# A small reciprocal root of one batch moved from GpSimd to VectorE

## Chip, core and metric

The kernel runs on one core of one Trainium2 chip. The metric is the device time of one execution in microseconds (us); the time before is the median of three timed executions. Besides these there is one profiled execution, from which every row below comes. Engines are named as in the profile: PE is TensorE, PEld its weight loads, DVE is VectorE, ACT is ScalarE, POOL is GpSimd, SP is SyncE.

## The reference

One pre-normalised transformer block over 4 batches of 512 tokens with 128 channels. Cut to what matters:

```
x  = x + attention(layernorm(x))     # 16 heads of 8 channels, ALiBi, causal softmax
z  = layernorm(x)                    # the second normalisation
x  = x + ffn(z)                      # 8 experts 128 -> 256 -> 128, all summed, times one gate
layernorm(x) = (x - mean(x)) / sqrt(var(x) + 1e-5)      # over the 128 channels
logits = rms_norm(z @ gate_w.T + gate_b) * rms_w;  g = max(softmax(logits / 0.5))
```

The change touches only `1 / sqrt(var + 1e-5)` in the second normalisation.

## The kernel before, in words

Tokens lie on the 128 partitions, so a batch is 4 tiles of 128 by 128, and a statistic of a batch is 128 by 4 numbers. Attention goes in 4 sets of 4 heads for each batch, which gives 16 steps; a step has 16 places, 0 to 15. The same tables fix, for every place, which instructions PE and DVE issue: each engine executes its list strictly in that order. `STAGES` gives for each side stage its step within the batch, its place, and by how many batches it trails. A stage with `(0, p, 1)` runs for batch b - 1 at place p of the first step of batch b. `FIRST_PLAN`, `EARLY_PLAN` (steps up to the fourth after the first) and `LATER_PLAN` place the attention units.

Attention for the next step begins with eleven maximum units: PE multiplies into one of three banks called `v_ring` (line 836), DVE takes the row maximum out of it (`max_unit`, line 1219) and frees the bank. When all are done, PE transposes the maxima (`transpose_max`, line 843) and DVE writes them out in two parts (`take_max`, lines 1235 and 1236). The exponent units go through another ring, `a_ring`: PE at lines 858 and 870, ACT at line 629. The products with v are at line 892.

The first step of batch 1 (the step to which the change belongs, for batch 0) runs on DVE in this order: at place 7 `take_attention` (line 1262) adds the residual and takes the statistics of the result (lines 1110 and 1113); one maximum unit at place 7, one at 9, one at 10, one of four parts at 11; `take_max` at place 12; `normalise_z` at place 13 (line 1119), which waits for `z_rstd_ready`; `take_zT` at place 15 (lines 1102 and 1103). PE's order in the same step is: the maximum units, an exponent unit and the products with v at place 11, `transpose_max` and an exponent unit at 12, one more exponent unit at 14, `transpose_z` (line 929) at 15, and then in the next step `ffn1` of batch 0 (lines 775 to 777), which needs `zT`.

The root is `inverse_sqrt`, a first guess by integer arithmetic and three Newton iterations, each instruction of which waits for the one before it:

```
def z_rstd(b):                      # POOL, line 537: 2 + 3 * 4 = 14 instructions
def root_z(b):                      # DVE, line 1138: fused, 2 + 3 * 3 = 11 instructions
    dve.wait_ge(z_stats_ready, b + 1)
    inverse_sqrt(dve, settle, rstd2[:], mv2[:, :, 1], 1.0, EPS_LN, rt[:, 0, :], rt[:, 1, :], fused=True)
    dve.sem_inc(z_rstd_ready, 1)
```

Before the change POOL does it for batches 0, 1 and 2, at the end of its part of steps (1, 0), (2, 0) and (3, 0); DVE does it for the last batch only, in the tail behind the last step (line 1393), where DVE has no other work at hand.

Of the kernel before, what the change touches and what calls it, by code (L numbers as in the profile page):

```python
# [76 lines left out]

STAGES = {
    "y_low": (2, 14, 0), "y_high": (0, 4, 1), "y_norm": (0, 5, 1), "attention": (0, 7, 1),
    "z_norm": (0, 13, 1), "z": (0, 15, 1), "logits": (2, 4, 1), "route": (3, 4, 1), "gates": (3, 15, 1),  # L80
    "ffn": (1, 14, 2), "x_stats": (0, 15, -1), "x_norm": (1, 7, -1), "x": (1, 10, -1), "k": (1, 12, -1),
    "q": (1, 15, -1), "v": (1, 14, -1), "b2": (2, 15, 0),
}
# [23 lines left out]
def block_kernel(nc, x, w_attn, w_proj, w1, w2, columns, rows, consts, out):  # L107
# [24 lines left out]
    with ExitStack() as ctx:  # L132
        def sb(name, shape, dt=F32):
            return ctx.enter_context(nc.sbuf_tensor(name, shape, dt))
# [82 lines left out]
        z = sb("z", [P, TB, C])  # L217
# [272 lines left out]
        def _(pool):  # L490
            def split(src, hi, lo, done, step):

                pool.tensor_copy(hi, src).then_inc(done, 1)
                pool.wait_ge(done, step + 1)
                pool.tensor_tensor(lo, src, hi.bitcast(F32), ALU.subtract).then_inc(done, 1)

            def split_low(b, part):

                full, hi, lo, parts, loads, count = (
                    (k_full, k_hi, k_lo, k_split, k_low_loaded[0] + k_low_loaded[1], K_LOW_LOADS * b),  # L500
                    (q_full, q_hi, q_lo, q_split, [q_loaded], q_count(b)))[part]
                pool.wait_ge(parts, 2 * b + 1)
                if b >= 1:
                    for loaded in loads:
                        pool.wait_ge(loaded, count)
                pool.tensor_tensor(lo[:], full[:], hi[:].bitcast(F32), ALU.subtract).then_inc(parts, 1)
# [6 lines left out]
            def load_k_low(b, half):  # L513

                if b == 0:
                    pool.wait_ge(k_const, QUADS * (half + 1))
                else:

                    pool.wait_ge(e_filled, UNITS * (SETS * (b - 1) + 2 * half + 2))
                pool.wait_ge(k_split, 2 * b + 2)  # L520
                for q in range(QUADS):
                    send_k(pool, k_lo, half, 1, q, k_low_loaded[half][q])
# [9 lines left out]
            def x_rstd(b):  # L532
                pool.wait_ge(x_stats_ready, b + 1)
                inverse_sqrt(pool, settle, rstd1[:], mv1[:, :, 1], 1.0, EPS_LN, var[:, 0, :], var[:, 1, :])
                pool.sem_inc(x_rstd_ready, 1)

            def z_rstd(b):
                pool.wait_ge(z_stats_ready, b + 1)
                inverse_sqrt(pool, settle, rstd2[:], mv2[:, :, 1], 1.0, EPS_LN, var[:, 0, :], var[:, 1, :])
                pool.sem_inc(z_rstd_ready, 1)  # L540

            def mask_probs(n):

                pool.wait_ge(e_freed, UNITS * n + KIND_END[0])
                triangle = probs[:, n % 2, :, 0:P]
                pool.affine_select(out=triangle, in_=triangle, compare_op=ALU.is_ge, fill=0.0, base=0,  # L546
                                   pattern=[[0, QUADS], [1, P]], channel_multiplier=-1).then_inc(probs_masked, 1)

            def norm_logits(b):

                pool.wait_ge(square_ready, b + 1)
                inverse_sqrt(pool, settle, inverse_rms[:], mean_square[:], 1.0 / E, EPS_F32, var[:, 0, :], var[:, 1, :])
                settle(pool.tensor_tensor(lg2[:], lg[:], inverse_rms[:].unsqueeze(2).to_broadcast([P, TB, E]), ALU.mult))
                pool.tensor_tensor(lg[:], lg2[:], rms_rows.unsqueeze(1).to_broadcast([P, TB, E]),
                                   ALU.mult).then_inc(logits_normed, 1)
# [21 lines left out]
            def residual(b):  # L577
                pool.wait_ge(xres_loaded, 16 * (b + 1))
                if b >= 1:
                    pool.wait_ge(x2_ready, b)  # L580
                pool.tensor_tensor(xb_res[:], x_res[:], b_proj_rows.unsqueeze(1).to_broadcast([P, TB, C]),
                                   ALU.add).then_inc(xb_ready, 1)

            for b in range(B):
                for s in range(SETS):
                    if b == 0 and s == 0:
                        pool.wait_ge(w1_loaded, 16)
                        split(w1_sb[:], w1_hi[:], w1_lo[:], w1_split, 0)
                        pool.wait_ge(rows_loaded, 32)
                        split(gate_sb, gate_parts[:, 0:E], gate_parts[:, E:2 * E], w1_split, 2)  # L590
                    if s == 0 and b >= 1:
                        load_k_low(b, 1)
                    if s == 1 and 1 <= b < B - 1:
                        x_rstd(b + 1)
                    if s == 2 and b + 1 < B:
                        split_low(b + 1, 1)
                        load_k_low(b + 1, 0)
                    mask_probs(SETS * b + s)
                    if s == 2 and b >= 1:
                        norm_logits(b - 1)  # L600
                    if s == 0 and b >= 1:
                        z_rstd(b - 1)
                    if s == 1 and b + 1 < B:
                        split_low(b + 1, 0)
                    if s == 2:
                        residual(b)
# [478 lines left out]
        def _(dve):  # L1085
# [3 lines left out]
            def v_bank():  # L1089

                uses[0] += 1
                dve.wait_ge(v_filled, uses[0])
                return v_ring[(uses[0] - 1) % V_BANKS]

            def settle(ins):

                steps[0] += 1
                ins.then_inc(dve_step, 1)
                dve.wait_ge(dve_step, steps[0])
# [38 lines left out]
            def root_z(b):  # L1138
# [4 lines that stand above are left out]
# [109 lines left out]
            def take_yT(b):  # L1252
                bank_ = v_bank()
                settle(dve.tensor_copy(yT[:], bank_[:]))
                dve.sem_inc(v_freed, 1)
                dve.sem_inc(yT_ready, 1)

            def take_attention(b):

                bank_ = v_bank()  # L1260
                dve.wait_ge(xb_ready, b + 1)
                settle(dve.tensor_tensor(x2[b % 2][:], bank_[:].rearrange("p (n c) -> p n c", n=TB), xb_res[:], ALU.add))
                dve.sem_inc(v_freed, 1)
                dve.sem_inc(x2_ready, 1)
                statistics(x2[b % 2], stats2, mv2, z_stats_ready)
# [60 lines left out]
            def side(b, s, k):  # L1326

                for stage, of in due(STAGES, b, s, k, B):
                    if stage == "y_low":
                        take_y(of, 0)  # L1330
                    if stage == "y_high":
                        take_y(of, 1)
                    if stage == "y_norm":
                        take_yT(of)
                    if stage == "attention":
                        take_attention(of)
                    if stage == "z_norm":
                        normalise_z(of)
                    if stage == "z":
                        take_zT(of)  # L1340
                    if stage == "logits":
                        take_logits(of)
                    if stage == "route":
                        route(of)
                    if stage == "gates":
                        take_gates(of)
                    if stage == "ffn":
                        take_ffn(of)
                    if stage == "b2" and of == 0:
                        dve.tensor_reduce(b2_sum[:], b2_cols, AX.X, ALU.add).then_inc(b2_ready, 1)  # L1350
                    if stage == "x_stats":
                        take_x(of)
                    if stage == "x_norm":
                        normalise_x(of)
                    if stage == "x":
                        take_xT(of)
                    if stage == "q":
                        take_q(of)
                    if stage == "k":
                        take_k(of)  # L1360
                    if stage == "v":
                        take_v(of)
# [117 lines left out]
```

## Time and profile before

| | us |
|---|---|
| median of three runs | 305.56 |
| lowest and highest | 305.35, 305.57 |
| the profiled execution | 304.81 |
| its span | 303.1 |
| PE busy | 285.4 (94%) |
| DVE busy | 205.6 (68%) |
| ACT busy | 187.8 (62%) |
| POOL busy | 90.1 (30%) |

The span runs from the first to the last instruction of the profiled execution; the execution's own time is 1.7 us longer. Busy times are of the span. Matmuls are pipelined, so their records overlap. The granted clock of PE, averaged over the span, is 0.994 of full speed.

### The profile page before, as it was taken

The numbers are of one execution on the slowest core, as the hardware profiler recorded it, in microseconds if no ns is written. First come the engines' busy times: TensorE is split into PE (matmuls) and PEld (weight loads), VectorE is DVE, ScalarE is ACT, GpSimd is POOL, SyncE is SP. The second block draws the span as 40 slices with busy tenths as digits, with TensorE's granted clock in tenths as the row PEclk, the third lists the DMA queues.
The fourth block names the chain that finished last, engine by engine and source line by source line (L and its number), as shares of the span: only waits on it lengthen the run. The fifth ranks groups of instructions, "written<-read, shape, count | busy, mean of one in ns | idle before, by whom it ended". The sixth has DMA issues, their size and how long they took to land.

```text
span 303.1 us, 5329 instructions
## 1 busy us (share of the span) xinstructions
PE 285.4 (94%) x1671; PEld 181.7 (60%) x1672; DVE 205.6 (68%) x829; ACT 187.8 (62%) x292; POOL 90.1 (30%) x213
## 2 busy tenths in 40 slices
PE   7887989999879999999999999999999999998995
PEld 2533654664557675757576667666566664656882
DVE  5788787887868684646768784648776831267882
ACT  6780625764467396857486396857396887535443
POOL 1459203602322155020430264020400241700070
PEclk9998999999999999999999999999999999999999
DMA  6541060401200041013000150011001000000101
GB/s 186 187 128 44 2 208 4 135 27 42 83 4 0 3 121 49 2 24 99 1 5 0 43 160 3 2 42 50 0 3 39 1 4 0 0 3 0 35 0 35
DMA packets 12827, 13.47 MB, mean 44 GB/s; under 512 B 2240, under 2 KB 9280, under 8 KB 12544
## 3 DMA queue, kind: packets, MB, share of 16 engines
q1 hardware_dynamic: 11660, 11.95, 12.7%
q0 software_dynamic: 1024, 1.05, 1.7%
q8 instruction: 13, 0.21, 0.3%
q10 hardware_dynamic: 116, 0.14, 0.2%
q14 instruction: 14, 0.11, 0.1%
HBM read 5.40 MB, written 1.05 MB: 21 GB/s over the span
## 4 chain that ended last, share of the span: by engine, by line
PE 69%; DVE 20%; issue 4%; POOL 3%; ACT 2%; ACTq 1%; DVEq 1%; POOLq 0%
DVE unused L1219 12%; PE ffn_bank L960 11%; PE v_ring L836 9%; PE pv_bank L892 8%; PE a_ring L858 8%; PE a_ring L775 6%; PE a_ring L777 5%; PE a_ring L776 5%; PE a_ring L870 2%; PE ffn_bank L783 2%; PE ffn_bank L973 1%; DVE z L1119 1%; PE v_ring L843 1%; PE ffn_bank L974 1%; PE ffn_bank L975 1%
## 5 line engine op out<-in xcount | busy, mean ns | idle before, releaser
L1219 DVE CUSTOM_DVE_ANT_0 unused<-v_ring,cst 128x256 bf16<-128x256 f32 (+3 forms) x256 | 111.7, 487 | 42.7 <-PE v_ring L836 37.6
L629 ACT ACTIVATE probs<-a_ring 128x512 f32<-128x512 f32 x160 | 87.2, 599 | 66.5 <-PE a_ring L870 41.4
L836 PE MATMUL v_ring<-k_stack,q_stack 128*128 128x512 f32 (+1 forms) x176 | 81.1, 490 | 3.6 <-DVE row_max L1219 1.8
L858 PE MATMUL a_ring<-q_stack,k_stack 128*128 128x512 f32 (+3 forms) x256 | 63.4, 329 | 0.3 <-ACT probs L629 0.3
L647 ACT ACTIVATE hidden<-a_ring,cols_sb 128x512 f32<-128x512 f32 x64 | 43.2, 688 | 29.3 <-PE a_ring L777 29.1
L858 PEld LDWEIGHTS a_ring<-q_stack,k_stack 128*128 128x128 f32 x256 | 45.2, 192 | 13.1 <-issue 5.5
L960 PE MATMUL ffn_bank<-hidden,w_sb 128*128 128x512 f32 x100 | 51.3, 598 | 0.0
L836 PEld LDWEIGHTS v_ring<-k_stack,q_stack 128*128 128x128 f32 x176 | 33.0, 193 | 23.7 <-issue 10.8
L892 PE MATMUL pv_bank<-probs,v_ones 128*32 128x256 f32 (+3 forms) x512 | 42.1, 440 | 0.0
L546 POOL TENSOR_SCALAR_AFFINE_SELECT probs<-probs 128x512 f32<-128x512 f32 x16 | 10.1, 632 | 101.2 <-ACT probs L629 101.2
L775 PE MATMUL a_ring<-zT_hi,w_hi 128*128 128x512 f32 x64 | 28.3, 443 | 0.8 <-DVEq L1105 0.8
L870 PE MATMUL a_ring<-score_mask,ident_bf 128*128 128x256 bf16 x96 | 27.1, 283 | 0.0
L777 PE MATMUL a_ring<-zT_hi,w_lo 128*128 128x512 f32 x64 | 25.2, 394 | 0.0
L776 PE MATMUL a_ring<-zT_lo,w_hi 128*128 128x512 f32 x64 | 25.1, 393 | 0.0
L353 POOL DMA_DIRECT2D k_stack<-k_lo x32 | 18.1, 567 | 20.4 <-PE a_ring L870 15.6
L892 PEld LDWEIGHTS pv_bank<-probs,v_ones 128*32 128x32 f32 x512 | 12.4, 109 | 15.9 <-issue 13.8
L1219 DVE DVE_READ_ACCUMULATOR2_ANT row_max<- 128x1 f32 x256 | 21.3, 83 | 0.0
L960 PEld LDWEIGHTS ffn_bank<-hidden,w_sb 128*128 128x128 f32 x100 | 16.9, 192 | 3.0 <-issue 1.0
L775 PEld LDWEIGHTS a_ring<-zT_hi,w_hi 128*128 128x128 f32 x64 | 12.0, 188 | 9.1 <-issue 4.4
L647 ACT ACT_TABLE_LOAD x12 | 15.4, 1283 | 0.2
L629 ACT ACT_TABLE_LOAD x11 | 14.1, 1283 | 0.2
L777 PEld LDWEIGHTS a_ring<-zT_hi,w_lo 128*128 128x128 f32 x64 | 12.0, 187 | 2.9
(137 smaller groups left out, 348.1 us busy)
## 6 DMA issues: line engine op xcount, KB each, us to landing
k_stack<-k_hi SPq DMA_DIRECT2D x60, 32.0 KB
q_stack<-q_hi SPq DMA_DIRECT2D x6, 256.0 KB
hidden<-w SPq DMA_DIRECT2D x1, 1024.0 KB, 8.5
k_stack<-k_lo POOLq DMA_DIRECT2D x32, 32.0 KB, 2.2
x_res<-x SPq DMA_DIRECT2D x4, 256.0 KB, 2.9
w_sb<-w SPq DMA_DIRECT2D x1, 1024.0 KB, 5.7
x_in<-x SPq DMA_DIRECT2D x3, 256.0 KB, 3.1
q_stack<-q_lo SPq DMA_DIRECT2D x3, 256.0 KB
```

The source lines that it names most:

```text
L353: queue.dma_start(k_stack[ROW_Q * q + g::ROW_D, 2 * half:2 * half + 2, q, :].bitcast(F32), part[rows:rows + QR // 2, :].bitcast(F32)).then ...
L629: act.activation(probs[:, n % 2, quads[0]:quads[-1] + 1, KIND_AT[kind]:KIND_AT[kind] + cols], a_bank()[:, 0:len(quads) * cols].rearrange(" ...
L647: act.activation(hidden[:, n % HB, :], a_bank()[:], ACT.Gelu, bias=b1_cols[:, m:m + 1]).then_inc(g_freed, 1)
L775: pe.matmul(dst, lhs[0], rhs[0], start=True, stop=False)
L776: pe.matmul(dst, lhs[0], rhs[1], start=False, stop=False)
L777: return pe.matmul(dst, lhs[1], rhs[0], start=False, stop=True)
L836: pe.matmul(dst, q_stack[b % 2][:, s, n * P:(n + 1) * P], k_stack[:, s, quads[0]:quads[-1] + 1, 0:cols], start=True, stop=True).then_inc(v ...
L858: last = pe.matmul(dst[:, at:at + P * (TB - j)], k_stack[:, s, q, j * P:(j + 1) * P], q_stack[b % 2][:, s, j * P:T], start=(at == 0), stop ...
L870: pe.matmul(diagonal, ident_bf[:], score_mask[:].unsqueeze(1).to_broadcast([P, blocks, P]), start=False, stop=True, skip_group_check=True) ...
L892: last = pe.matmul(pv_bank[QR * q:QR * (q + 1), j * P:T], v_ones[b % 2][:, j, s, q, :], probs[:, n % 2, q, at:at + cols], start=(s % 2 == ...
L960: pe.matmul(ffn_bank[:], w2_sb[:, m, :], hidden[:, n % HB, :], start=(m == 0), stop=(m == NT - 1)).then_inc(ffn2_done, 1)
L1219: ins = dve.tensor_tensor_reduce(unused[:, (uses[0] - 1) % V_BANKS, at:at + cols], bank_[:, at:at + cols], cst[:, C_MASK + T - cols:C_MASK ...
```

## The change

The root of batch 0 is taken by `root_z(0)` on DVE, as a new stage `z_root` at place 9 of the first step of batch 1, ahead of the maximum unit of that place. POOL's call for that batch goes; those of batches 1 and 2, and DVE's of batch 3, stay.

```
 STAGES = {
-    "z_norm": (0, 13, 1), "z": (0, 15, 1), ...
+    "z_root": (0, 9, 1), "z_norm": (0, 13, 1), "z": (0, 15, 1), ...

 # POOL
-                    if s == 0 and b >= 1:
+                    if s == 0 and b >= 2:
                         z_rstd(b - 1)

 # DVE, side()
+                    if stage == "z_root" and of == 0:
+                        root_z(of)
                     if stage == "z_norm":
                         normalise_z(of)
```

## Rows read from the trace of the kernel before

**Rows 1.** The page: busy by engine, and the granted clock in 40 slices.
```profile
PE 285.4 (94%) x1671; PEld 181.7 (60%) x1672; DVE 205.6 (68%) x829; ACT 187.8 (62%) x292; POOL 90.1 (30%) x213
PEclk9998999999999999999999999999999999999999
```
**Rows 2.** Who waited for whom on PE, 90 to 256 us: total, times, longest.
```profile
PE v_ring L929 <- DVE z L1119: 0.4, 2, 0.2
PE a_ring L858 <- ACT probs L629: 0.3, 1, 0.3
```
**Rows 3.** The chain of waits around the root: start, us, what.
```profile
79.51 0.39 DVE mv L1113 x4
...
79.99 0.20 POOL var L368
...
83.61 0.21 POOL rstd L379
```
**Rows 4.** Timeline of DVE: start, us, what, [idle before it and its releaser].
```profile
79.81 0.66 DVE L1219 CUSTOM_DVE_ANT_0 unused<-v_ring,cst 128x512 bf16<-128x512 f32 x1
80.39 0.55 DVE L1219 CUSTOM_DVE_ANT_0 unused<-v_ring,cst 128x384 bf16<-128x384 f32 x1
...
82.40 0.08 DVE L1219 DVE_READ_ACCUMULATOR2_ANT row_max<- 128x1 f32 x1
82.91 0.28 DVE L1235 TENSOR_SCALAR m_hi<-v_ring 16x128 fp32r<-16x128 f32 x1 [0.43 <-PE v_ring L843]
83.23 0.28 DVE L1236 SCALAR_TENSOR_TENSOR m_lo<-v_ring,m_hi 16x128 fp32r<-16x128 f32 x1
83.98 1.11 DVE L1119 TENSOR_SCALAR z<-x,mv,rstd 128x128 f32<-128x128 f32 x4 [0.47 <-POOLq L540]
```
**Rows 5.** Timeline of DVE elsewhere: last batch's root, gates and maxima, 132 to 134.
```profile
267.23 0.17 DVE L368 TENSOR_SCALAR rt<-mv 128x4 f32<-128x4 f32 x1
...
269.21 0.16 DVE L374 SCALAR_TENSOR_TENSOR rstd<-rt,rstd 128x4 f32<-128x4 f32 x1
269.60 1.11 DVE L1119 TENSOR_SCALAR z<-x,mv,rstd 128x128 f32<-128x128 f32 x4 [0.23 <-DVEq L1142]
...
132.13 0.19 DVE L1296 TENSOR_REDUCE rt<-lge 128x4 f32<-128x32 f32 x1 [0.24 <-DVE m_lo L1236]
...
132.98 0.16 DVE L1300 TENSOR_TENSOR gate<-rt 128x4 f32<-128x4 f32 x1
133.18 0.69 DVE L1219 CUSTOM_DVE_ANT_0 unused<-v_ring,cst 128x512 bf16<-128x512 f32 x1
```
**Rows 6.** Timeline of PE in the same stretch.
```profile
82.60 0.28 PE L843 MATMUL v_ring<-cst,row_max 128*16 128x128 f32 x1 [0.22 <-DVEq L1227]
...
83.32 0.28 PE L870 MATMUL a_ring<-score_mask,ident_bf 128*128 128x256 bf16 x1
85.15 0.66 PE L929 MATMUL v_ring<-cst,z 128*128 128x128 f32 x4 [1.55 <-DVE z L1119]
...
87.57 0.51 PE L775 MATMUL a_ring<-zT_hi,w_hi 128*128 128x512 f32 x1
```
**Rows 7.** Stretches: length, PE PEld DVE ACT POOL busy (x), PEclk, DMA, GB/s.
```profile
24.00:26.00 2.00, 1.10 (x7) 0.47 (x4) 1.57 (x13) 0.00 (x0) 1.94 (x4) 1.00 0.23 52
26.00:28.00 2.00, 1.30 (x4) 0.37 (x2) 1.68 (x7) 0.00 (x0) 1.91 (x2) 0.95 0.21 45
28.00:30.00 2.00, 2.00 (x5) 1.30 (x5) 1.74 (x8) 0.38 (x1) 2.00 (x1) 0.50 0.04 10
30.00:32.00 2.00, 2.00 (x10) 1.69 (x9) 1.48 (x5) 1.78 (x4) 1.71 (x3) 0.70 0.00 0
80.00:84.00 4.00, 2.85 (x19) 1.46 (x19) 3.07 (x19) 1.32 (x3) 2.75 (x14) 1.00 0.00 0
84.00:88.00 4.00, 2.85 (x32) 1.70 (x33) 2.90 (x9) 1.64 (x2) 0.00 (x0) 1.00 0.03 8
```
**Rows 8.** The chain of waits at the kernel's start: PE's idle products.
```profile
1.52 6.91 PE ffn_bank L783 x18
```

More of the change, by code:

```diff
@@ L79 @@
     "y_low": (2, 14, 0), "y_high": (0, 4, 1), "y_norm": (0, 5, 1), "attention": (0, 7, 1),
-    "z_norm": (0, 13, 1), "z": (0, 15, 1), "logits": (2, 4, 1), "route": (3, 4, 1), "gates": (3, 15, 1),
+    "z_root": (0, 9, 1), "z_norm": (0, 13, 1), "z": (0, 15, 1), "logits": (2, 4, 1), "route": (3, 4, 1), "gates": (3, 15, 1),
     "ffn": (1, 14, 2), "x_stats": (0, 15, -1), "x_norm": (1, 7, -1), "x": (1, 10, -1), "k": (1, 12, -1),
```

## The prediction, made before the result was known

> **What bounds the kernel now.** I read the page first: PE is busy for 94% of the span and no other engine for more than 68% [rows 1]. A busy share is an average, so I asked next what PE waits for. Between 90 and 256 us only two groups of waits are of PE itself, 0.4 and 0.3 us [rows 2]: over more than half of the span PE runs its list with no slack, so whatever reaches PE late at 90 us ends the kernel that much later, with at most 0.7 us to be made up. At places ahead of 90 us it does wait, and the change lies in one of them.
>
> The chain of waits shows which: the statistics of the second normalisation end at 79.90, POOL takes the root from 79.99 to 83.82, and the normalisation of z follows on DVE at 83.98 [rows 3, 4]. PE has then been idle for 1.55 us in front of its transposes of z at 85.15 [rows 6]. Looked at so, POOL's 3.83 us look like the thing to shorten. But the chain names only the last arrival. The timeline of DVE shows what it did meanwhile: four maximum units until 82.48, then the two parts of the maxima, the second one ending at 83.51 [rows 4]. The usual gap behind such an instruction is 0.24 us [rows 5], so DVE couldn't have begun z before 83.75 even with a root that cost nothing. POOL's root is late by 83.98 - 83.75 = 0.23 us, and this is all that its removal can give. Two chains of nearly the same length meet at z, and the change takes its 3.8 us off one and lays its new work on the other.
>
> **POOL's part.** Its 14 instructions for batch 0 go. What it gives: 0.23 us at z at most. POOL isn't otherwise waited for here, and it has been busy for 30% of the span [rows 1], so nothing else comes earlier.
>
> **DVE's part.** It gains 11 small instructions. The price is in the last batch's root, the same instructions: the first starts at 267.23, the last ends at 269.21 + 0.16 = 269.37, so 2.14 us, about 0.2 each [rows 5]. What follows can start 0.04 us later, as a maximum unit does behind the last of the gates (133.14 to 133.18), or 0.23 us later, as z did in the last batch, where it waited for the root's own semaphore [rows 5]. At its front, the maximum units overlap by 0.08 us (79.81 + 0.66 = 80.47 against a start at 80.39 [rows 4]), which the root may cost too. So DVE's list grows by 2.18 us at least and by 2.14 + 0.23 + 0.08 = 2.45 at most; I take 2.25, since a maximum unit follows whose operands are long ready, as behind the gates.
>
> What is queued behind it: the maximum units of places 9, 10 and 11, the two parts of the maxima, z. PE's three multiplications for these units are not held up, since the bank of the last of them comes free with the unit ahead of the root. But the transpose of the maxima is, and it stands in PE's list ahead of two exponent units: it started at 82.60 having waited for DVE [rows 6], and will start at about 84.85. There is no cover on DVE: its only idle time between 80.39 and 83.51 is the 0.43 us ahead of the first part of the maxima [rows 4], and this is a wait for PE's transpose, which itself waits for DVE's last maximum. So it moves along and absorbs nothing. z starts at 83.75 + 2.25 = 86.00 in place of 83.98: **2.0 us late**, between 1.9 and 2.2. The maxima's transfers from SP start 2.25 us later as well; the exponents that need them come only after the feed-forward tiles of the next step, so this costs nothing. ACT's exponents of this step move with PE's and are followed by a wait.
>
> Behind z all is one chain: transposes on PE, the split on DVE, the first feed-forward product at 87.57 [rows 6], now at 89.6. From there PE is full. The 2.0 us go to the end.
>
> **The clock of PE.** The delay also changes PE's idle time. With the numbers above PE has nothing from 82.38 (82.60 - 0.22) to 84.85, then works for 1.0 us (82.60 to 83.60 before [rows 6]), then waits until z is there, 87.15: 1.0 us of work in 4.8. Before, PE was busy for 5.7 of the 8 us from 80 to 88, and the clock stayed at 1.00 [rows 7]; now it will be 3.7. The trace has one fall: the clock went to 0.50, which is 1.2 instead of 2.4 GHz, at 27.8 (0.95 over the 2 us to 28), after PE had been busy for 2.2 of 3.8 us. It came back at about 31.2, as 0.70 over 30 to 32 leaves 1.2 us at half speed, so it lasted 3.4 us with PE busy all through [rows 7]. The stretch to come is emptier than that one, so I count on a fall, somewhere between 85 and 88.
>
> Its price is half of the time that PE works at the low level. If it comes at the beginning, at 84.9, and lasts 3.4 us, only 1.1 us of it is behind 87.15, and it costs 0.6 us. Where all of the 3.4 is worked it costs 1.7. The upper bound comes from the start: 18 idle products take 6.91 us there [rows 8]. A product of 512 columns takes 0.21 us at 2.4 GHz and 0.43 at 1.2, so about 14 of them, 6 us, ran at the low level although PE did nothing but multiply: that would cost up to 2.9 us. (The granted clock is given as 1.00 for that stretch in the page; the durations say otherwise, so I take it as a bound and no more.) I take **1.8 us**, the 1.7 of a stay like the one seen and a little for a longer one.
>
> The Trainium skill, "TensorE: Matmul & The Clock Gate", Part 1, says that the half rate is the default and that activity is what releases it. By that rule the emptier stretch should fall too; with a fall the sum is 3.8 us, without one 2.0. That the trace shows a single fall, behind a stretch with little work, agrees with it.
>
> **The sum.** 2.0 + 1.8 = 3.8 us. The profiled execution took 304.81 us, its span plus 1.7, so the changed kernel's would be 308.6 with a span of 306.9. The median shown is 0.75 above the profiled one; added to the median the same sum gives 305.56 + 3.8 = 309.4.
>
> **Rivals.** *The clock holds.* Then only the delay of z is left: 305.56 + 2.0 = 307.6. For it: only one fall is there to judge from, and from 80 to 88 PE has already waited for 2.3 us without one [rows 7]. Against it: the idle time there nearly doubles.
>
> *DVE's instructions are cheaper behind maximum units than in the tail.* The three roots that DVE takes before have nothing beside them, and here a price of 0.07 each would give 0.8 us for the root, z at 84.55 and 306.1 in all. Against it: the gates, between a maxima pair and a maximum unit, are spaced at 0.2 us too (132.98 to 133.18 [rows 5]). The Trainium skill, "VectorE: DVE Perf Modes", section on the TRN2 errata, gives 58 cycles plus the elements for an operation within SBUF, about 0.065 us for one of these as an estimate; the rows' 0.2 us decides.
>
> *The other side: PE's wait for z disappears.* If DVE could do z right behind the root, at about 82.8, the 1.55 us that PE waits at 85.15 would go: 304.0. It would need DVE to hold z ahead of the remaining maxima, or PE to reach z's transposes without the maxima's transpose. Both lists are in fixed order, with z at place 13 and the maxima at 9 to 12, and PE's transposes of z behind the maxima's [rows 4, 6]. The point from which it decides is DVE idle time of more than 2.25 us between 80.4 and 83.75; there is 0.43 and none of it free. Without any such idle time the gain ends at the 0.23 us.
>
> **How the numbers follow.** The clock falls: 0.70, with times from 305.56 + 1.9 + 0.6 = 308.1 to 305.56 + 2.2 + 2.9 = 310.7. The clock holds: 0.22, from 307.3 to 307.8. Cheap instructions: 0.02. The other side: 0.03, and 0.03 for no effect, a wait later in the kernel that takes it all up. The range leaves out the last three, and the corner in which the longest stay at the low clock meets the longest root: 307.3 to 310.5. A measurement of this kernel can tell about 0.2% or 0.6 us from no change. Slower by more: 0.94; within: 0.03; faster: 0.03.
>
> **What would show it.** In the timeline of DVE: eleven small instructions from about 80.4, the maxima's first part at about 85.2, z at 86.0 with no releaser on POOL. On PE: the transpose of the maxima at 84.85 after 2.5 us of idle time, the transposes of z at 87.15 after 1.3, the first feed-forward product near 89.6 or later. The granted clock between 84 and 92 decides between the first two cases; with a fall the products of v and the first feed-forward products take double their time. It would be wrong in its first step if z starts before 85.9, and wrong as a whole if PE's waits beyond 90 us shrink by what z lost.

## The result, and the profile after

| | before | after |
|---|---|---|
| median of 6 | 305.46 us | 308.89 us |
| lowest and highest | 304.07, 305.69 | 308.61, 310.08 |
| profiled execution | 304.81 | 308.61 |
| its span | 303.1 | 306.8 |

The ratio of after to before is 1.0121, with a 95% interval of 1.0094 to 1.0149: the kernel is 3.4 us slower. Forecast were 309.4 and, for the profiled execution, 308.6 with a span of 306.9. The sum came out nearly exact, but not all of its terms did, as will be seen.

The page after: busy time by engine and the granted clock, to be held against [rows 1].

```profile
PE 286.4 (93%) x1672; PEld 181.8 (59%) x1672; DVE 207.2 (68%) x840; ACT 187.6 (61%) x292; POOL 88.0 (29%) x199
PEclk9999999999959999999999999999999999999999
```

DVE has 11 instructions more, POOL 14 fewer; both totals move by about 2 us and tell nothing of the 3.7 us that the span grew. What has moved is in the last line: the dip of the clock at the beginning of the kernel is gone, and a deeper one stands in the twelfth slice, where the change is.

The chain of waits of the changed kernel around z, against [rows 3]:

```profile
78.67 0.38 DVE mv L1113 x4
...
81.52 0.17 DVE rstd L374
...
85.31 1.12 DVE z L1119 x4
...
86.48 1.11 PE v_ring L929 x4
...
88.34 2.72 PE pv_bank L892 x24
91.06 0.57 PE a_ring L775
```

POOL has left the chain, as was meant. Between the root and z the chain now runs through DVE's maxima, and z starts 85.31 - 78.67 = 6.64 us behind the start of the aggregate, against 83.98 - 79.51 = 4.47 before [rows 3]: 2.17 us later. The two rows on PE at the end say that there is more: the transposes take 1.11 us in place of 0.66 [rows 6], and the 24 products with v 2.72 us. In the timeline of PE in the kernel before these products have this row:

```profile
86.14 1.50 PE L892 MATMUL pv_bank<-probs,v_ones 128*32 128x384 f32 x24
```

The timeline of DVE, against [rows 4]:

```profile
79.55 0.08 DVE L1219 DVE_READ_ACCUMULATOR2_ANT row_max<- 128x1 f32 x1
79.55 0.17 DVE L368 TENSOR_SCALAR rt<-mv 128x4 f32<-128x4 f32 x1
...
81.52 0.16 DVE L374 SCALAR_TENSOR_TENSOR rstd<-rt,rstd 128x4 f32<-128x4 f32 x1
81.87 0.56 DVE L1219 CUSTOM_DVE_ANT_0 unused<-v_ring,cst 128x384 bf16<-128x384 f32 x1 [0.19 <-DVE rstd L374]
...
84.39 0.28 DVE L1235 TENSOR_SCALAR m_hi<-v_ring 16x128 fp32r<-16x128 f32 x1 [0.43 <-PE v_ring L843]
84.71 0.28 DVE L1236 SCALAR_TENSOR_TENSOR m_lo<-v_ring,m_hi 16x128 fp32r<-16x128 f32 x1
85.31 1.11 DVE L1119 TENSOR_SCALAR z<-x,mv,rstd 128x128 f32<-128x128 f32 x4 [0.33 <-DVE m_lo L1236]
```

The root takes 81.68 - 79.55 = 2.13 us, and 0.19 us pass until the maximum unit behind it. In the kernel before this unit starts 80.39 - 79.51 = 0.88 us behind the aggregate [rows 3, 4], where the root starts now (79.55 - 78.67 = 0.88). It now starts 81.87 - 78.67 = 3.20 us behind it, 2.32 us later. The 0.43 us of idle time ahead of the first part of the maxima has moved along with its full length. z is held by the maxima's second part, not by POOL.

The timeline of PE, against [rows 6]:

```profile
80.47 1.07 PE L892 MATMUL pv_bank<-probs,v_ones 128*32 128x512 f32 x8
84.08 0.28 PE L843 MATMUL v_ring<-cst,row_max 128*16 128x128 f32 x1 [2.55 <-DVEq L1227]
...
85.04 0.44 PE L870 MATMUL a_ring<-score_mask,ident_bf 128*128 128x256 bf16 x1
86.48 1.11 PE L929 MATMUL v_ring<-cst,z 128*128 128x128 f32 x4 [1.01 <-DVE z L1119]
...
88.27 2.79 PE L892 MATMUL pv_bank<-probs,v_ones 128*32 128x384 f32 x24
90.99 0.64 PE L775 MATMUL a_ring<-zT_hi,w_hi 128*128 128x512 f32 x1
```

The stretches, with the columns of [rows 7] (the granted clock is the third from the end), against [rows 7]:

```profile
24.00:28.00 4.00, 2.38 (x9) 0.86 (x7) 3.25 (x19) 0.00 (x0) 3.86 (x5) 1.00 0.23 52
28.00:32.00 4.00, 3.68 (x19) 2.64 (x18) 3.94 (x16) 2.62 (x6) 3.92 (x4) 1.00 0.03 6
80.00:84.00 4.00, 1.53 (x12) 0.44 (x10) 3.50 (x23) 0.60 (x1) 0.00 (x0) 1.00 0.00 0
84.00:88.00 4.00, 2.91 (x13) 2.21 (x13) 2.04 (x7) 2.48 (x3) 0.00 (x0) 0.56 0.03 8
88.00:92.00 4.00, 4.00 (x30) 1.88 (x29) 3.33 (x14) 0.00 (x0) 0.92 (x5) 0.58 0.00 0
```

PE waits 2.55 us for the maxima and 1.01 us for z. Within this the granted clock falls to 0.50, the lower of its two levels, 1.2 instead of 2.4 GHz. Over 84 to 88 the mean is 0.56, so 3.5 us of it are low, and over 88 to 92 it is 0.58, so 3.4 us: about 6.8 us in one piece, from 84.5 to 91.3. From 86.48 to 91.3 PE is busy throughout at half speed; half of these 4.8 us, 2.4 us, is what the low clock costs by this reading, since the work in front of 86.48 is followed by a wait. By the first feed-forward product the delay has grown to (90.99 - 78.67) - (87.57 - 79.51) = 4.26 us. Behind it nothing is made up: PE's own waits from 92 to 260 us are still only the two kinds of [rows 2].

The same stretches from 24 to 32 us show what isn't in the forecast. In the profile of before the clock fell there [rows 7]; in that of after it holds at 1.00, with the same work (2.38 us busy of 4 against 1.10 + 1.30 = 2.40). The second parts of the first two sets of maxima, the first two rows in the kernel before and the last two in the changed one, show what this is worth:

```profile
26.22 0.28 DVE L1236 SCALAR_TENSOR_TENSOR m_lo<-v_ring,m_hi 16x128 fp32r<-16x128 f32 x1
35.23 0.28 DVE L1236 SCALAR_TENSOR_TENSOR m_lo<-v_ring,m_hi 16x128 fp32r<-16x128 f32 x1
...
26.26 0.28 DVE L1236 SCALAR_TENSOR_TENSOR m_lo<-v_ring,m_hi 16x128 fp32r<-16x128 f32 x1
34.38 0.28 DVE L1236 SCALAR_TENSOR_TENSOR m_lo<-v_ring,m_hi 16x128 fp32r<-16x128 f32 x1
```

They are 9.01 us apart with the fall and 8.12 without. The whole chain is therefore 79.51 - 78.67 = 0.84 us ahead when it comes to the changed place. The accounts of the two profiled executions close as follows: 2.17 for z, 0.84 to the other side, and the rest of 306.8 - 303.1 = 3.7, which is 2.4 us, for the low clock near z, as much as the 4.8 us at half speed give.

### The profile page after: what moved, and what is told of

It reads as the page before. It is cut to its first block, busy times and chain, and to the rows that moved or that the text cites. A ratio compares the mean times of both kernels' runs of the same rounds, so it can differ in the third digit from the quotient of the medians.

```text
span 306.8 us, 5327 instructions
## 1 busy us (share of the span) xinstructions
PE 286.4 (93%) x1672; PEld 181.8 (59%) x1672; DVE 207.2 (68%) x840; ACT 187.6 (61%) x292; POOL 88.0 (29%) x199
## 4 chain that ended last, share of the span: by engine, by line
PE 66%; DVE 22%; issue 4%; POOL 2%; ACT 2%; DMA 2%; ACTq 1%; DVEq 1%; POOLq 0%
DVE unused L1219 13%; PE ffn_bank L960 11%; PE pv_bank L892 9%; PE v_ring L836 8%; PE a_ring L858 8%; PE a_ring L775 6%; PE a_ring L777 5%; PE a_ring L776 5%; PE a_ring L870 2%; PE v_ring L843 1%; PE ffn_bank L973 1%; PE ffn_bank L975 1%; PE ffn_bank L974 1%; PE v_ring L921 1%; DVE z L1119 1%
## 5 line engine op out<-in xcount | busy, mean ns | idle before, releaser
L892 PE MATMUL pv_bank<-probs,v_ones 128*32 128x256 f32 (+3 forms) x512 | 43.4, 451 | 0.0
L546 POOL TENSOR_SCALAR_AFFINE_SELECT probs<-probs 128x512 f32<-128x512 f32 x16 | 10.2, 635 | 102.0 <-ACT probs L629 102.0
```

The lines of the kernel that those rows point to most:

```text
L892: last = pe.matmul(pv_bank[QR * q:QR * (q + 1), j * P:T], v_ones[b % 2][:, j, s, q, :], probs[:, n % 2, q, at:at + cols], start=(s % 2 == ...
```

## The experiments

Executions of one kernel differ here in how often the clock falls, so each time is read together with the mean granted clock of its execution. A mean of 0.989 over 307 us stands for 0.011 x 2 x 307 = 6.8 us at the low level.

**The clock's part: idle products in PE's waits.** The changed kernel, with multiplications whose result nobody reads, issued where PE only waits:

```
+                        if (b, s) == (1, 0):          # PE, ahead of place k's work
+                            idle_units({11: 4, 12: 10, 15: 5}.get(k, 0))
```

> The changed kernel with idle products on PE (four ahead of place 11, ten ahead of the maxima's transpose, five ahead of z's transposes), which only fill time in which it waits. Theory A, the loss is 2.0 to 2.2 us of a later z and about 2.3 us at the low clock: the granted clock stays at 1.00 from 80 to 96 us and the time falls to about 306.5 to 307.6, that is 1.3 to 2.3 under the changed kernel. Theory B, the loss is all in the lists of DVE and PE and the clock costs nothing where PE has slack: the time stays at 308.9 within 0.4.

Measured: a median of 307.77 us (306.77 to 308.83), ratio to before 1.0089 (1.0064 to 1.0114). That is 1.1 us under the changed kernel and a little over the upper edge of what was expected. In the profile the clock held from 80 to 96 us, but in all but one of the executions the mean clock was 0.993 or 0.994: they had one other fall of 3.4 us, in the profile at 28.7 us. The one with 0.998 took 306.77. So the clock near z is worth something, and a second fall, 50 us earlier, blurs all comparisons. The kernel before with the same kind of products:

> The kernel before with four idle products ahead of place 11 and six ahead of z's transposes. Theory A: the kernel before keeps its clock in this stretch anyway, so its time stays within 0.3 us of 305.5; if it falls in some of its executions, the longer ones get shorter. Theory B: the same time, since the products lie within waits.

Measured: 304.83 us (304.09 to 305.72), ratio 0.9986 (0.9965 to 1.0006), not to be told from no change. Its times stand in groups: those with a clock of 0.997 or more took 304.1 to 305.1 us, those with 0.989 to 0.993 took 305.4 to 305.7. The median lies below the band expected, since 7 of its 12 executions are in the faster group, against 5 of 23 of the kernel before beside them. In its profile the clock fell near 11 us and near 28 us and held from 80 to 100 us, so the products, which come at 80 us and later, are not seen to prevent any fall; why the groups differ in size was not found.

**The fall at 28 us.** Products in the waits from 24 to 28 us only, in the kernel before:

```
-            idle_units(2)
+            idle_units(5)
             transpose_max(0, 0)
 ...
                         max_unit(*unit)               # set 1, before the first step
+                        idle_units(1)
```

> The kernel before, with idle products on PE in the waits from 24 to 28 us only: three more ahead of the first maxima's transpose, one behind each of the next four maximum units. Theory E, the executions of the kernel before with a mean granted clock of 0.991 to 0.994 (305.5 us) against those at 1.000 (304.2) differ by one fall of the clock at about 28 us: with the products the clock holds there, all executions are at 0.997 or more and the median falls by 0.8 to 1.3 us, to about 304.3 to 304.7. Theory F, the 1.3 us are something else: the two groups of times stay, with the median near 305.5.

Measured: 304.42 us (304.11 to 306.12) beside 305.59 of the kernel before, ratio 0.9965 (0.9942 to 0.9989). Ten of twelve executions had a clock of 0.997 or more, where all had been expected to. The stretches of its profile, to be held against [rows 7]:

```profile
24.00:28.00 4.00, 3.54 (x15) 1.52 (x15) 3.25 (x19) 0.00 (x0) 3.85 (x5) 1.00 0.24 53
28.00:32.00 4.00, 3.72 (x18) 2.55 (x19) 3.95 (x17) 2.36 (x5) 3.92 (x3) 1.00 0.01 4
```

PE does more work and the kernel is 1.2 us faster. Theory E holds in the main: the kernel before loses about that much to one fall of the clock, in most of its executions, though not in all. In the three kernels that have these products, this one and the two of the next part, 33 of 36 executions had a clock of 0.997 or more, against 14 of 68 of the kernel before beside the experiments.

**Both places at once, before and after.** With the clock held throughout, what remains is the change's effect on the order of work alone.

> The changed kernel with idle products in both places. Theory A: with the clock held throughout, what is left over the kernel before at a full clock (304.2) is the later z alone, 2.0 to 2.3 us: a median of 306.2 to 306.6, with executions within 0.4 of each other. Theory B, part of what is left is no matter of z: a median outside of 306.0 to 306.8.

> The kernel before with idle products in both places, the waits from 24 to 28 us and those ahead of place 11 and of z's transposes. Theory E: no fall of the clock ahead of the tail in any execution, a median of 304.2 to 304.5, and as its gain over the first place alone only that rare executions at 306 and more go. Theory F, the second place adds work to PE: the median is above that with the first place alone by 0.3 us or more.

Measured: 306.29 us (306.15 to 306.97) with the change, 304.36 us (303.98 to 304.90) without. Ratios to the kernel before: 1.0029 (1.0011 to 1.0046) and 0.9968 (0.9950 to 0.9987). Their medians are 1.93 us apart, their lowest values 2.17. Two executions of the changed one took 306.96 and 306.97 us at a full clock, the other ten 306.15 to 306.41, where all had been expected within 0.4; the first of them is the profiled one. There the aggregate in front of z starts at 79.46, against 78.66 in the profile without the change, and the statistics of the kernel's start are already 1.1 us later (13.26 against 12.18): that delay is not of the changed place. Of the executions without the change one had a clock of 0.991, at 304.90 us. The timeline of PE in the profile of the changed one:

```profile
82.27 2.33 PE L788 MATMUL ffn_bank<-ident_bf 128*128 128x512 bf16 x10
84.88 0.28 PE L843 MATMUL v_ring<-cst,row_max 128*16 128x128 f32 x1 [0.28 <-DVEq L1230]
...
87.28 0.66 PE L929 MATMUL v_ring<-cst,z 128*128 128x128 f32 x4 [0.32 <-DVE z L1122]
...
89.71 0.51 PE L775 MATMUL a_ring<-zT_hi,w_hi 128*128 128x512 f32 x1
```

Its stretches:

```profile
80.00:84.00 4.00, 3.69 (x21) 1.54 (x21) 3.47 (x20) 0.60 (x1) 0.00 (x0) 1.00 0.00 0
84.00:88.00 4.00, 3.40 (x20) 1.92 (x19) 2.46 (x15) 2.37 (x3) 0.00 (x0) 1.00 0.01 3
```

The transposes of z take 0.66 us again, and from them to the first feed-forward product it is 2.43 us against 4.51 in the changed kernel. The idle products end before what PE waits for arrives, so they hold nothing up. The kernel without the change and with products in both places is the fastest of all that were run here, together with the one that has them at the early place only (304.42; the two can't be told apart).

**The changed kernel once more,** beside these:

> The changed kernel once more, beside the two with idle products. Theory A: two groups of times, near 308.7 with a mean granted clock of 0.988 or 0.989 (the fall near z alone) and near 310.0 with 0.983 (that at 28 us too), none at 0.992 or over; from the lower group to the kernel with products in both places it is 2.2 to 2.5 us, the price of the low clock near z. Theory B: one group, or one near 306.5 with the clock at 0.997 or more.

Measured: 309.11 us (308.70 to 310.31), ratio 1.0124 (1.0092 to 1.0156). Four executions at a clock of 0.989 took 308.70 to 309.26, two at 0.983 took 309.68 and 310.31; none was above 0.989, so the fall near z comes every time. From the middle of the four, 308.9, to 306.29 it is 2.6 us, a little more than expected and than the 2.4 of the trace.

**POOL's part.** The root is left to POOL, and DVE computes one as well that nobody reads:

```
-                    if s == 0 and b >= 2:
+                    if s == 0 and b >= 1:
                         z_rstd(b - 1)
 ...
-                        root_z(of)
+                        spare_root(of)        # the same 11 instructions, into rt
```

> POOL keeps the first batch's root, and DVE takes a second one at place 9 whose result nobody reads. Theory A, only DVE's longer list counts and POOL's part is worth nothing: the time is that of the changed kernel, 308.9 within 0.4, and z starts 6.3 to 6.4 us behind the start of the maximum unit of place 7. Theory C, POOL's part is worth something on its own: the time lies above the changed kernel by 0.5 us or more.

Measured: 310.14 us (308.97 to 310.41), ratio 1.0154 (1.0128 to 1.0180). The median is above the expected band, since three of the five executions had the early fall too (clock 0.982 and 0.983). The two at 0.988 and 0.989 took 309.20 and 308.97, as the changed kernel's do (308.7 to 309.3). z stands at 86.59 - 80.10 = 6.49 us behind the aggregate, against 6.64 in the changed kernel, in the timeline of DVE:

```profile
80.10 0.38 DVE L1113 BATCH_NORM_AGGREGATE mv<-stats 128x2 f32<-128x6 f32 x4
...
86.59 1.12 DVE L1119 TENSOR_SCALAR z<-x,mv,rstd 128x128 f32<-128x128 f32 x4 [0.33 <-DVE m_lo L1241]
```

The 0.15 us between them are the gap behind the root: this one raises no semaphore, and the next maximum unit starts 0.04 us behind it (82.95 + 0.16 = 83.11, against 83.15), not 0.19. So the loss is there with POOL's work in place; it comes with DVE's longer list. The other half of the question, what POOL's root had cost:

```
+            pool.memset(rstd2[:], 1.0).then_inc(z_rstd_ready, 1)
 ...
-                    if s == 0 and b >= 1:
+                    if s == 0 and b >= 2:
                         z_rstd(b - 1)
```

> The kernel before with the root of the first batch left out: its place is taken by ones, written at the start. Theory A, POOL's root was late for z by 0.23 us only: z starts about 0.2 us sooner behind the maxima's second part and the time is within 0.3 us of before. Theory C, PE's wait of 1.55 us for z is the root's: the time falls by 1 us or more.

Measured: 305.00 us (303.92 to 305.91), ratio 0.9985 (0.9962 to 1.0007). The median is 0.6 us below the kernel before, more than the 0.3 expected, and again by the size of the groups: five of its ten executions had a full clock and took 303.9 to 304.7 us, five had 0.991 to 0.994 and took 305.3 to 305.9, as the kernel before does in its two groups. The rows of DVE, then the one of PE:

```profile
80.12 0.38 DVE L1114 BATCH_NORM_AGGREGATE mv<-stats 128x2 f32<-128x6 f32 x4
...
83.83 0.28 DVE L1237 SCALAR_TENSOR_TENSOR m_lo<-v_ring,m_hi 16x128 fp32r<-16x128 f32 x1
84.44 1.12 DVE L1120 TENSOR_SCALAR z<-x,mv,rstd 128x128 f32<-128x128 f32 x4 [0.33 <-DVE m_lo L1237]
...
85.61 0.66 PE L930 MATMUL v_ring<-cst,z 128*128 128x128 f32 x4 [1.40 <-DVE z L1120]
```

z comes 4.32 us behind the aggregate instead of 4.47: taking the whole root away is worth 0.15 us at z. PE still waits 1.40 us for z. Theory C falls.

**The size.** The root taken twice on DVE (`spare_root` behind `root_z`):

> The changed kernel, with DVE taking the root a second time behind the first, result unread. Theory A (what DVE's list grows by reaches the end in full): z starts 2.15 us later still, 8.4 to 8.6 us behind the start of the maximum unit of place 7, and executions with the same number of clock falls take 2.0 to 2.4 us more than the changed kernel's: about 311. Theory D, part of DVE's growth is given back later: under 1.5 us more.

Measured: 311.19 us (310.04 to 313.01), ratio 1.0191 (1.0141 to 1.0241). The timeline of DVE:

```profile
78.66 0.38 DVE L1113 BATCH_NORM_AGGREGATE mv<-stats 128x2 f32<-128x6 f32 x4
...
87.55 1.12 DVE L1119 TENSOR_SCALAR z<-x,mv,rstd 128x128 f32<-128x128 f32 x4 [0.33 <-DVE m_lo L1241]
```

z is 8.89 us behind the aggregate, 2.25 more than in the changed kernel. The first feed-forward product is later by the same 2.25 (93.23 - 78.66 = 14.57 us behind the aggregate, against 90.99 - 78.67 = 12.32), and the profiled span is 309.6, 2.8 more: in the profile the second root reaches the end in full. The 0.5 us beyond it are clock, which stays low for 10.2 us here, 1.6 us of them behind that product against 0.3 in the changed kernel. By the profile theory D falls. The times alone decide less: the median is 2.1 to 2.3 us above the changed kernel's two, but the four executions had clocks from 0.977 to 0.987, and the fastest of them is only 1.4 us above the fastest of the changed kernel.

**The place.** The root at place 12 instead of 9 (`"z_root": (0, 12, 1)`), where DVE waits for PE anyway:

> The changed kernel with the root at place 12, ahead of the two parts of the maxima, in place of 9. Theory A: the maxima's transpose and PE's exponents run as in the kernel before, the 0.43 us in which DVE waits for the transpose now cover that much of the root, so z is 1.7 to 1.8 us late in place of 2.2. PE's idle time is one stretch of some 3.2 us; if the clock falls again, the time is 0.2 to 0.8 under the changed kernel's, 308.1 to 308.7; if it holds, about 307.2. Theory C, the place is wrong but the move is right: a time at or under 305.5.

Measured: 309.83 us (308.70 to 310.08), ratio 1.0134 (1.0089 to 1.0178). z is 1.94 us late instead of 2.17 (86.12 - 79.71 = 6.41 behind the aggregate): the wait is covered, but a gap of 0.22 us stands behind the root. The time did not follow, and my forecast of 308.1 to 308.7 missed. Three of the four executions had the early fall as well, but the fourth took 308.70, no better than the changed kernel's best. What was won at z went into the clock, as far as one profile shows it: PE's idle time is in one piece and its work behind it at the low level. The first feed-forward product starts 91.80 - 79.71 = 12.09 us behind the aggregate instead of 12.32, but the low level ends about 1.0 us behind that product instead of 0.3. In the timeline of PE:

```profile
87.29 1.11 PE L929 MATMUL v_ring<-cst,z 128*128 128x128 f32 x4 [3.49 <-DVE z L1119]
```

and in the stretches behind it:

```profile
88.00:92.00 4.00, 4.00 (x29) 1.73 (x29) 3.17 (x13) 0.00 (x0) 0.35 (x2) 0.50 0.02 6
92.00:96.00 4.00, 4.00 (x16) 3.26 (x17) 0.94 (x5) 2.70 (x4) 2.40 (x13) 0.89 0.00 0
```

**The other side.** z normalised right behind the root, at place 9, ahead of the maxima:

```
                         root_z(of)
+                        normalise_z(of)
-                    if stage == "z_norm":
+                    if stage == "z_norm" and of >= 1:
```

> The changed kernel with the first batch's z normalised right behind its root at place 9, ahead of the maxima. Theory A, PE gets to z's transposes only through the maxima's transpose, and all of DVE's list stands in front of that: the maxima's transpose starts 1.0 us later still, z's transposes follow without a wait for z, and the time is that of the changed kernel within 0.5. Theory C, a z that is ready early frees PE of its wait: the time falls to about 304 to 305.5.

Measured: 308.73 us (307.21 to 308.96), ratio 1.0103 (1.0075 to 1.0130). The timeline, with the row of z on DVE and those of PE:

```profile
82.04 1.11 DVE L1119 TENSOR_SCALAR z<-x,mv,rstd 128x128 f32<-128x128 f32 x4 [0.23 <-DVEq L1142]
...
85.28 0.38 PE L843 MATMUL v_ring<-cst,row_max 128*16 128x128 f32 x1 [3.61 <-DVEq L1227]
...
86.79 1.06 PE L929 MATMUL v_ring<-cst,z 128*128 128x128 f32 x4
```

z is ready at 83.15, and PE's transposes of it follow at 86.79 with no wait. The wait has only gone over to the maxima's transpose, from 2.55 to 3.61 us. This is what the fixed lists impose: an early z doesn't help as long as PE reaches it through the maxima. The transposes start 86.79 - 78.80 = 7.99 us behind the aggregate, 0.2 later than in the changed kernel (86.48 - 78.67 = 7.81). The two shortest times, 307.21 and 307.38, had a clock of 0.994 and 0.991; in the profile the low level lasted 3.4 us there in place of 6.8. Why it comes back sooner in some executions was not tried.

## Why the prediction came out as it did

**The two chains, and POOL's part: right.** POOL's root was put down as late by 0.23 us. Without any root z came 0.15 us sooner (4.32 against 4.47 behind the aggregate); the gap behind the maxima's second part is 0.33 us in front of z, with its two waits, where I had taken 0.24 from another place.

**DVE's part: right, a little low.** Expected were 2.14 us for the root, a growth of 2.25 and z late by 2.0, between 1.9 and 2.2. Measured were 2.13, 2.32 and 2.17. The first unit behind the root waited 0.19 us, near the 0.23 of the row with the root's semaphore, where I had taken a value near the 0.04 of the gates; that `spare_root`, which raises no semaphore, left 0.04 shows which row was the nearer one. The overlap of 0.08 us in front cost nothing. With the clock held, the kernels with and without the change are 1.93 us apart by their medians. Of the Trainium skill, "VectorE: DVE Perf Modes", section on the TRN2 errata, the prediction had drawn on the table's 58 cycles plus the elements. The same section says that this row under-predicts the duration of a single operation. The trace agrees with that: the root's instructions last 0.16 to 0.17 us and start 0.2 us apart, where the table's row gives 0.065 us as an estimate.

**No cover: right.** The 0.43 us of DVE's idle time moved along, and PE's waits behind 92 us are what they were. By the letter the prediction's own sign of a wrong first step was there: z started at 85.31, before 85.9. That sign was given as a time from the start of the kernel, and the chain came to this place 0.84 us early. Counted from the aggregate, 85.9 stands for 6.39 us and z took 6.64. A sign in the middle of a kernel should be given as a distance from an event near it.

**The clock falls: right in kind, mis-sized.** The step that failed is the price of 1.8 us for the low clock. I had taken the one stay that the trace showed, 3.4 us, and a little more; it lasted 6.8 us, in both profiles of the changed kernel, and PE worked through the last 4.8 us of it in the first (86.48 to 91.3) and the last 5.6 in the second (86.55 to 92.1). Half of that is 2.4 and 2.8 us; the idle products say 2.6. In the first profile it also began at 84.5, in front of the stretch from 85 to 88 in which I expected it. The bounds of 0.6 and 2.9 us held it. With multiplications of no use in PE's waits the granted clock stayed at 1.00 from 80 to 88 us. This agrees with the Trainium skill's rule that activity releases the clock ("TensorE: Matmul & The Clock Gate", Part 1).

**The fall at 28 us: not in the prediction.** I read it as a fixed part of the kernel. It comes in most executions of the kernel before (17 of 23 in one set lie at a clock of 0.991 to 0.994 and 305.1 to 305.8 us) and in fewer of the changed kernel's (3 of 12 at 0.983). It was absent in the profiled execution after, which was 0.84 us ahead for that reason. The terms that were too small, 0.17 us at z and 0.6 us for the clock, were made up by this: that the span of 306.9 met the measured 306.8 was luck. So in part was the median: the 0.75 us between the profiled execution and the median of before were added, and after the change that distance is 0.28.

**The rivals.** A clock that holds would have been 307.6; with products in both places it is 306.3, and 307.8 with the early fall left in. Cheap instructions are excluded by the rows. The other side, PE without its wait for z, did not come about even with z normalised first: the wait went over to the maxima's transpose. One sum of the chances was off: the 306.1 us of cheap instructions lies within 0.6 us of 305.56, so the chance of slower by more than 0.6 us was 0.92 by its parts, not 0.94.

## What to carry to other kernels

Where an instruction waits, ask when its own engine could have issued it without that wait: a releaser that is 3.8 us long in the chain was worth 0.15 us here. Work moved to an engine whose list another one waits for, in order, can cost its full length even if the engine is idle for a third of the time, as it did here. And before a gap on PE is widened, look at the granted clock around it: the idle time is paid once, the half speed behind it again. Idle products in the gap are a cheap way to tell the two apart, or to win something (here 0.3% on the kernel before).

## What the runs showed of the hardware

Whether the clock falls in a given stretch can differ between executions of one kernel: from 24 to 28 us PE was busy for 2.40 of 4 us in the profile of before and 2.38 in that of after, and it fell in the one and not in the other. From 24 us to the first of these falls, at 27.8, PE had three idle times, the longest of 0.90 us:

```profile
25.59 0.28 PE L843 MATMUL v_ring<-cst,row_max 128*16 128x128 f32 x1 [0.90 <-DVEq L1227]
...
26.61 0.50 PE L836 MATMUL v_ring<-k_stack,q_stack 128*128 128x512 f32 x1 [0.27 <-DVEq L1238]
27.54 1.27 PE L836 MATMUL v_ring<-k_stack,q_stack 128*128 128x384 f32 x2 [0.42 <-DVE row_max L1219]
```

A low level once entered lasted 3.4, 6.8 or 10.2 us in the profiles here, the longest where PE had the least work (the root taken twice), which makes its price hard to read off a single fall. Whether it depends on where in the kernel's time the gap lies stays open.
